# An output quarter and a score block change places in TensorE's program

## The diff under test

In the slot of TensorE the last output quarter and the second score block change places. Nothing else is changed.

```diff
                 pv_product(i - 2, 0, parity)
                 scores(i - 1, 0)
                 kv_product(i)
+                out_product(i - 3, 1, 1)
                 scores(i - 1, 1)
-                out_product(i - 3, 1, 1)
                 q_product(i, 1)
                 scores(i - 1, 2)
                 pv_product(i - 2, 1, parity)
```

## The program it belongs to

```python
proj = t_emb @ W_ada.T + b_ada
scale, shift = (proj[:, :C], proj[:, C:])
h = (x - mu) * jax.lax.rsqrt(var + LN_EPS)
h = h * (1.0 + scale[:, None, :]) + shift[:, None, :]
q = (h @ Wq.T)...            # 16 heads
c_kv = h @ Wkd.T             # latent, 256
k = (c_kv @ Wku.T)...        # 4 heads
v = (c_kv @ Wvu.T)...
q = q * cos + _rotate_half(q) * sin      # k alike
scores = jnp.einsum('bhtd,bhsd->bhts', q, k_exp) / sqrt(HEAD_DIM)
attn = jax.nn.softmax(scores, axis=-1)
y = jnp.einsum('bhts,bhsd->bhtd', attn, v_exp)
out = y.transpose(0, 2, 1, 3).reshape(B, T, C) @ Wo.T
return x + out
```

## Baseline

| what | before |
|---|---|
| time, median of 3 runs | 2081.61 us (2081.39 to 2081.98) |
| the profiled execution: its own time, its span | 2080.87 us, 2079.1 us |
| granted TensorE clock, mean over the span | 0.989 |
| TensorE matmuls busy | 2000.3 us (96%) |
| TensorE weight loads busy (beside the matmuls) | 1568.9 us (75%) |
| VectorE busy | 1426.7 us (69%) |
| ScalarE busy | 1353.3 us (65%) |
| GpSimd busy | 1121.7 us (54%) |

### Its profile

One profiled execution on the slowest core, in us unless ns is written; L12 is line 12 of the kernel. 1 busy time (PEld: TensorE's weight loads), 2 busy tenths in 40 slices (PEclk: granted clock), 3 DMA queues, 4 the chain that ended last, 5 costly groups with the idle time before them and its releaser, 6 DMA issues.

```text
span 2079.1 us, 33841 instructions
## 1 busy us (share of the span) xinstructions
PE 2000.3 (96%) x9672; PEld 1568.9 (75%) x9672; DVE 1426.7 (69%) x2466; ACT 1353.3 (65%) x3597; POOL 1121.7 (54%) x905
## 2 busy tenths in 40 slices
PE   5779999999999999999999999999999999999997
PEld 3557777777777777777777777777877777777775
DVE  5767667667767767767767767767767766776663
ACT  2656666676676676676676676666666666667653
POOL 0545555555555555555555555555555555555552
PEclk9889999999999999999999999999999999999999
DMA  9335455455455445445445445545545545445433
GB/s 378 114 94 132 116 133 132 117 132 132 118 130 134 118 128 136 120 124 140 119 120 139 126 116 138 132 115 134 137 116 131 134 116 134 131 117 132 123 97 97
DMA packets 308322, 271.79 MB, mean 131 GB/s; under 512 B 107856, under 2 KB 271824, under 8 KB 307280
## 3 DMA queue, kind: packets, MB, share of 16 engines
q1 hardware_dynamic: 308304, 271.58, 48.6%
HBM read 86.37 MB, written 34.08 MB: 58 GB/s over the span
## 4 chain that ended last, share of the span: by engine, by line
PE 58%; ACT 12%; POOL 8%; DMA 5%; SPq 5%; issue 4%; DVE 3%; POOLq 0%; ACTq 0%; DVEq 0%
PE bank_b L393 16%; PE bank_g L393 11%; PE bank_h L393 10%; ACT qt L614 10%; PE bank_c L393 8%; POOL qt L1083 8%; PE bank_pair L463 5%; DMA q_raw<-qsq 5%; SPq L246 5%; PE bank_a L393 4%; PE bank_h L475 3%; DVE pa L841 2%; ACT pa L567 2%; PE bank_g L475 1%; DVE wo L902 0%
## 5 line engine op out<-in xcount | busy, mean ns | idle before, releaser
L1083 POOL TENSOR_TENSOR qt<-q_raw,qt 64x512 fp32r<-64x512 f32 x256 | 413.7, 1616 | 79.8 <-ACT qt L614 64.9
L393 PE MATMUL bank_g<-wo,yt 128*128 128x512 f32 x1536 | 381.8, 398 | 10.2 <-DVE wo L902 8.1
L393 PEld LDWEIGHTS bank_g<-wo,yt 128*128 128x128 f32 x1536 | 284.8, 189 | 121.2 <-issue 50.3
L393 PE MATMUL bank_h<-wo,yt 128*128 128x512 f32 x1536 | 373.6, 392 | 0.0
L393 PE MATMUL bank_b<-wq,ht 128*128 128x512 f32 x1536 | 362.2, 391 | 0.0
L393 PE MATMUL bank_a<-wq,ht 128*128 128x512 f32 x1536 | 361.4, 390 | 0.0
L614 ACT ACTIVATE qt<-q_raw 64x512 fp32r<-64x512 f32 x256 | 288.6, 1127 | 84.4 <-DMA q_raw<-qsq 82.9
L393 PEld LDWEIGHTS bank_b<-wq,ht 128*128 128x128 f32 x1536 | 289.4, 188 | 61.4
L393 PEld LDWEIGHTS bank_h<-wo,yt 128*128 128x128 f32 x1536 | 284.9, 188 | 59.2 <-issue 0.8
L393 PEld LDWEIGHTS bank_a<-wq,ht 128*128 128x128 f32 x1536 | 284.3, 188 | 56.3
L625 ACT ACTIVATE pa<-pa,neg_max 128x128 f32<-128x128 f32 x512 | 199.6, 391 | 187.1 <-DVE neg_max L846 187.0
(11 more groups left out here) (83 smaller groups left out, 2819.9 us busy)
## 6 DMA issues: line engine op xcount, KB each, us to landing
xs<-in_x SPq DMA_DIRECT2D x64, 512.0 KB, 3.8
xt<-xsq SPq DMA_DIRECT2D x256, 128.0 KB, 2.7
q_raw<-qsq SPq DMA_DIRECT2D x512, 64.0 KB, 2.1
pa<-psq SPq DMA_DIRECT2D x256, 128.0 KB, 2.9
pb<-psq SPq DMA_DIRECT2D x256, 128.0 KB, 2.6
res<-in_x SPq DMA_DIRECT2D x64, 512.0 KB, 4.0
out_y<-res SPq DMA_DIRECT2D x128, 256.0 KB, 2.2
ada_w<-in_w_ada SPq DMA_DIRECT2D x8, 1024.0 KB, 12.2
```

Of the source, the lines that this page charges most:

```text
L393: mm = pe.matmul(bank_ap, stationary(s, k), moving(m, k), start=(k == n_k[0] and (s, m) == PASSES[0]), stop=(k == n_k[1] and (s, m) == PAS ...
L1083: pool.tensor_tensor(qt[others, n, :, side, :], q_raw[rows, :, :].rearrange("p t j -> p j t"), qt[rows, n, :, side, :].bitcast(F32), ALU.s ...
```

## Measured

Run time went down by 1.3%.

| what | before | after |
|---|---|---|
| time, median | 2081.70 us (2081.39 to 2081.98, 4 runs) | 2053.55 us (2053.30 to 2056.36, 4 runs) |
| ratio after to before, 95% interval | | 0.9868 (0.9851 to 0.9885) |
| the profiled execution: its own time, its span | 2080.87 us, 2079.1 us | 2053.41 us, 2051.6 us |
| TensorE matmuls busy | 2000.3 us (96%) | 1988.5 us (97%) |
| VectorE, ScalarE, GpSimd busy | 1426.7, 1353.3, 1121.7 us | 1428.3, 1352.9, 1121.8 us |

The account below looks back on a forecast made before the run. The prediction took TensorE to bound the kernel where the change acts. A saving of 0.29 to 0.35 us a row in 62 rows made 18 to 22 us, with nothing given back: a gain of 20 us, 2061.5 us, range 2053 to 2070.

Parts of the forecast that it names:

- The second block no longer waits: Second score block on TensorE: VectorE's sum came 0.28 us after the kv matmuls; 2.91 us of output matmuls cover that.
- ScalarE and VectorE slip by only some 0.4 us, and nothing of it reaches TensorE: Second block ends some 2.6 us later; its copy and sum slip some 0.4 us, within VectorE's 1.40 us of idle.
- The danger that the forecast named: VectorE's queue slides past its idle, next row's input split comes late; 0.5 us in 62 rows, near 2113 us; slower: 0.03.
- The gain of a row is 0.28 + 0.07 = 0.35 us, or 0.29 by the mean wait: Ahead of the second block: 0.28 us idle plus block time 0.71 against 0.64; mean wait 0.22 us gives 0.29.
- The gain could be larger, as the first matmul after a wait brings its load late: On TensorE behind a wait, the first matmul's weight load also comes late; no separate size, hence a range of 2053 to 2070.

## Afterwards

### Why the prediction was right, and its gain too small

The forecast was a gain of 20 us, 2061.5 us, in a range of 2053 to 2070. Measured: 2053.55 us, a gain of 28.2 us, at the range's lower edge.

**The main cause.** TensorE sets the time. The four score blocks of a row share two banks, so the second may start only when ScalarE has copied and VectorE has added up the first. From the start of the first block to the start of the second this took 2.41 us in the row looked at, and TensorE had only 1.97 us of work for that time, the first block itself (0.58) and the kv matmuls (1.39). In the kernel before the four steps are:

```profile
1019.46 0.75 PE L463 MATMUL bank_pair<-kt,qt 128*128 128x256 f32 x4
1020.40 0.60 ACT L567 ACTIVATE pa<-bank_pair 128x512 f32<-128x512 f32 x1
1021.03 0.69 DVE L841 TENSOR_TENSOR pa<-bank_pair,pa 128x512 f32<-128x512 f32 x1 [0.83 <-ACT pa L567]
1021.87 0.71 PE L463 MATMUL bank_pair<-kt,qt 128*128 128x256 f32 x4 [0.28 <-DVE pa L841]
```

The output quarter now fills the rest, and the row fell from 30.97 to 30.51 us. That the wait is the cause, and not the order, was shown by two runs. With the changed order and the wait put ahead of the quarter, the kernel took 2081.91 us, as long as before (2082.02), and 0.41 of the 0.46 us of a steady row were back. With only 3 of the 12 matmuls put ahead of the block it took 2052.91 us, the whole gain.

**The second block no longer waits: right.** No TensorE wait of a steady row is left in the trace, and the chain that ended last is 91% TensorE where it had been 58%.

**ScalarE and VectorE slip by only some 0.4 us, and nothing of it reaches TensorE: right.** ScalarE's copy slipped by 0.22 us and VectorE's sum by 0.24 us against the kv matmuls (the figures of the forecast, 1025.1 less 1024.63, made it nearly 0.5), and VectorE's cast of the next row's h came 0.50 us earlier with TensorE. The danger that the forecast named, a slide of VectorE's queue by most of the quarter's 2.91 us, did not come: before the change ScalarE's exponentials had kept the copy waiting until 1024.63, though the block started at 1021.87.

**The gain of a row is 0.28 + 0.07 = 0.35 us, or 0.29 by the mean wait: the mechanism right, the term too small.** It measured 0.46 us. In the row that the forecast used, the idle column showed 0.28 us, but the start of the kv matmuls and that of the block lay 1.83 us apart, and without a wait they lie 1.39 us apart: 0.44 us. The kv group is listed as busy for 1.55 us, and when no wait stands behind it, its successor starts 0.16 us before that end. This overlap is lost at a wait and is booked as busy. The block behind the wait then had 0.54 us to its successor, 0.47 without: 0.07, as forecast. Together 0.51 us in that row, which is one of the longer ones; in the mean of 58 rows the kv term is 1.78 - 1.39 = 0.39 us and the sum 0.46. The mean wait of the profile's list had the same fault, and one more, as no wait under 0.15 us is in the list: with the wait moved ahead of the quarter it shows 4.6 us in 24 waits from 200 to 1900 us, and the kernel is 28 us slower than without it. 0.29 to 0.35 us in 62 rows gave the 18 to 22 us; 0.46 in 62 rows gives 28.5.

The Trainium skill, in "Perfetto Trace Analysis", section "Tensor Engine Instruction (MATMUL, LD_WEIGHTS)", states that the end of a TensorE instruction in the profile is computed from its size and a delay of SBUF, and not observed. This trace agrees: the kv group's 1.55 us is the same with a wait behind it and without, while its successor's start moves from 1.83 to 1.39 us. The Trainium skill, in "TensorE: Matmul & The Clock Gate", section "Architectural detail: the array is 16× 32×32, not 1× 128×128", states that TensorE's queue can pull a weight load ahead of matmuls in flight. The weight loads of the two traces agree. Behind the wait, in the kernel before, the load starts 0.03 us ahead of its matmul at 1021.87:

```profile
1021.84 0.53 PEld L463 LDWEIGHTS bank_pair<-kt,qt 128*128 128x128 f32 x4 [0.67 <-issue]
```

Without a wait, in the kernel after, it starts 0.23 us ahead of its matmul at 1009.89:

```profile
1009.66 0.65 PEld L463 LDWEIGHTS bank_pair<-kt,qt 128*128 128x128 f32 x4
```

A load can also be late where no wait of TensorE is listed. In the kernel after, the load of the row's first block starts together with its matmul at 1005.17, and this block has 0.58 us to its successor:

```profile
1005.17 0.54 PEld L463 LDWEIGHTS bank_pair<-kt,qt 128*128 128x128 f32 x4 [0.81 <-issue]
```

No run here tells how much of the 0.07 us behind the wait is the late load.

**The gain could be larger, as the first matmul after a wait brings its load late: right in direction, for another reason.** What the wait cost behind it was 0.07 us, which the sum already had. All that was missing, 0.16 us in the row looked at and 0.17 in the mean, was the lost overlap ahead of the wait. So it was luck that the range reached down to 2053 us and held the result at its edge.

### What to carry to other kernels

Price a TensorE wait by start-to-start distances of the groups around it, against the same groups where they run without a wait, and not by the idle column or the list of waits; here these showed 0.28 of 0.51 us in one row, and 0.22 of 0.46 in the mean. When one buffer serves a chain of blocks, add up the round trip of block, copy and sum from start to start (2.33 to 2.41 us here) and compare it with the block itself and the independent work behind it, 1.97 us here. What is missing, 0.36 to 0.44 us, is what more work has to fill: 0.69 us of it gave the whole gain, 2.75 us gave no more. Before moving work into such a gap, look at what the engines behind it were doing at the time: the later block cost nothing that was measured, as ScalarE was busy until just before it came.

### What the runs showed of the hardware

A group of six 128x512 matmuls is listed as 1.55 us in all kernels, whatever follows; its successor started after 1.39 us without a wait, and after 1.78 us in the mean of 58 rows with the wait ahead of the block, 1.68 with it ahead of the quarter. A group behind a wait took longer to its successor's start: 0.54 against 0.47 us for four 128x256 matmuls, 2.88 against 2.75 us for twelve 128x512 matmuls. With the copy put ahead of the split, so that ScalarE stood ready, the copy of a 128x512 block started 0.11 us after the listed end of the block's matmuls. The next block started 0.14 us after the end of VectorE's sum; the output quarter, where it waited for that sum, 0.04 us after it.
